# A unit of the rounded input and of its remainder takes 272 bytes in place of 264

**Profiler page.** How to read it: one execution, slowest core, us unless ns; L and a number is a source line. 1 busy time by engine, 2 the same in 40 slices (tenths; PEclk the granted TensorE clock), 3 DMA queues, 4 the chain that set the end, 5 groups by cost and what they waited for, 6 DMA issues and landing times.

```text
span 2965.2 us, 104418 instructions
## 1 busy us (share of the span) xinstructions
PE 2908.7 (98%) x45200; PEld 2065.8 (70%) x45200; DVE 2357.1 (79%) x4184; ACT 1388.4 (47%) x3107; POOL 1416.3 (48%) x1040
## 2 busy tenths in 40 slices
PE   8999999999999999999999999999999999999986
PEld 6877777777777777777777767777777777777731
DVE  6678788788888888888887888878888888888876
ACT  4654544544544445445445445444454454454410
POOL 5654544545545445445454454454454454554510
PEclk9999999999999999999999999999999999999975
DMA  4379999999999999999999999999999999999989
GB/s 144 134 224 285 279 284 284 280 281 280 286 281 281 286 277 285 278 282 287 277 283 284 281 284 282 284 278 283 277 287 282 279 287 278 283 287 277 284 238 304
DMA packets 122101, 809.13 MB, mean 273 GB/s; under 512 B 21574, under 2 KB 23622, under 8 KB 23622
## 3 DMA queue, kind: packets, MB, share of 16 engines
q1 hardware_dynamic: 121414, 808.03, 91.2%
q10 hardware_dynamic: 576, 0.02, 0.0%
HBM read 538.22 MB, written 269.75 MB: 272 GB/s over the span
## 4 chain that ended last, share of the span: by engine, by line
PE 95%; DMA 4%; SPq 0%; DVE 0%; ACT 0%; issue 0%; DVEq 0%; ACTq 0%
PE ps_conv L593 77%; PE ps_mix L611 15%; PE ps_mix L593 2%; DMA out_dram<-xres 1%; DMA out_dram<-xin 1%; DMA xin<-in_x_dram 1%; SPq L235 0%; DMA xres<-in_x_dram 0%; DVE xres L453 0%; PE ps_mix L629 0%; DMA box_scratch<-Y 0%; SPq L242 0%; PE ps_mix L634 0%; PE ps_mix L625 0%; DVE Y L398 0%; DMA Y<-in_L_conv_w_dram 0%
## 5 line engine op out<-in xcount | busy, mean ns | idle before, releaser
L308 POOL TENSOR_TENSOR lo<-xT,hi 128x1088 fp32r<-128x1088 f32 (+1 forms) x512 | 1149.7, 2272 | 503.3 <-PE ps_conv L593 487.4
L333 ACT ACTIVATE hi<-xT 128x1088 fp32r<-128x1088 f32 (+1 forms) x512 | 543.2, 1092 | 1234.0 <-DVE xT L435 1230.8
L593 PE MATMUL ps_conv<-hi,whi 32*128 32x512 f32 x11904 | 817.5, 417 | 4.2 <-ACT hi L333 3.2
L593 PEld LDWEIGHTS ps_conv<-hi,whi 32*128 32x128 f32 x11904 | 591.2, 186 | 303.1 <-ACT Y L350 193.6
L593 PE MATMUL ps_conv<-hi,wlo 32*128 32x512 f32 x11904 | 796.8, 408 | 0.0
L593 PE MATMUL ps_conv<-lo,whi 32*128 32x512 f32 x11904 | 791.9, 408 | 0.0
L453 DVE SCALAR_TENSOR_TENSOR xres<-ps_mix,ob,xres 128x1024 f32<-128x1024 f32 x496 | 614.0, 1280 | 119.7 <-PE ps_mix L611 105.2
L593 PEld LDWEIGHTS ps_conv<-lo,whi 32*128 32x128 f32 x11904 | 624.1, 186 | 122.0
L593 PEld LDWEIGHTS ps_conv<-hi,wlo 32*128 32x128 f32 x11904 | 614.8, 186 | 125.5
L316 POOL TENSOR_TENSOR wlo<-boxes,whi 128x160 fp32r<-128x160 f32 x512 | 260.1, 529 | 917.5 <-PE ps_conv L593 819.1
L508 DVE TENSOR_SCALAR Y<-ps_conv,cbias 128x512 f32<-128x512 f32 x496 | 349.8, 747 | 401.0 <-PE ps_conv L593 401.0
(11 more groups left out here) (68 smaller groups left out, 335.7 us busy)
## 6 DMA issues: line engine op xcount, KB each, us to landing
xin<-in_x_dram SPq DMA_DIRECT2D x256, 1024.0 KB, 5.2
xres<-in_x_dram SPq DMA_DIRECT2D x496, 512.0 KB, 7.4
out_dram<-xres SPq DMA_DIRECT2D x496, 512.0 KB, 5.8
xin<-in_x_dram SPq DMA_DIRECT2D x16, 512.0 KB, 9.9
out_dram<-xin SPq DMA_DIRECT2D x16, 512.0 KB, 10.7
boxes<-box_scratch SPq DMA_DIRECT2D x16, 80.0 KB, 1.9
box_scratch<-Y SPq DMA_DIRECT2D x1, 1120.0 KB
box_scratch<-Y SPq DMA_DIRECT2D x1, 160.0 KB
```

The lines of the kernel that those rows point to most:

```text
L308: nc.gpsimd.tensor_tensor(lo[:, G * a:G * z, 0:KW], xT[:, G * a:G * z], hi[:, G * a:G * z, 0:KW].bitcast(f32), ALU.subtract).then_inc(lo_d ...
L333: nc.scalar.activation(hi[:, G * a:G * z, 0:KW], xT[:, G * a:G * z], ACT.Copy).then_inc(hi_done, 1)
L593: last = mm(bank(c, par, mix), taps(w, c, par, r, s), windows(src, c, r, s), start=(k == 0), stop=(k == LAST))
```

**Old kernel.**

| | before |
|---|---|
| median of three runs | 2962.42 us |
| the profiled execution's own time | 2967.02 us |
| its span | 2965.2 us |
| TensorE, matmuls busy | 2908.7 us (98%) |
| VectorE busy | 2357.1 us (79%) |
| ScalarE busy | 1388.4 us (47%) |
| GpSimd busy | 1416.3 us (48%) |
| mean busy share of the 16 DMA engines, 700 to 1200 us | 0.94 |
| granted TensorE clock, 20 to 2700 us | 1.00 |
| chain that ended last | PE 95%, DMA 4% |

**Task.**

```python
xm = _dwconv(x, w7, b7, 3) + _dwconv(x, w5, b5, 2) + _dwconv(x, w3, b3, 1)
y = jnp.mean(xm, axis=(2, 3))
y = jax.nn.relu(y @ fc1_w.T + fc1_b)
y = jax.nn.sigmoid(y @ fc2_w.T + fc2_b)
x_se = xm * y[:, :, None, None]
out = jnp.einsum('nchw,oc->nohw', x_se, w1x1[:, :, 0, 0]) + b1x1[None, :, None, None]
return out + x
```

**Change tried.** A unit of hi and of lo gets two more words behind its second half (2 x 33 + 2 = 68 words, 272 bytes). The streams of the matmuls step by the new size, and the two writers address the two halves of each unit by a pattern of one more dimension. The two words are neither written nor read.

```diff
     SL = KW + 1
+    UP = 2 * SL + 2
...
-        hi = sb("hi", [P, U * G, SL], f32r)
-        lo = sb("lo", [P, U * G, SL], f32r)
+        hi = sb("hi", [P, U, UP], f32r)
+        lo = sb("lo", [P, U, UP], f32r)
...
+        def runs(tile, a, z):
+
+            return tile[:, a:z, 0:G * SL].rearrange("p u (g k) -> p u g k", g=G)[:, :, :, 0:KW]
+
...
-                    nc.gpsimd.tensor_tensor(lo[:, G * a:G * z, 0:KW], xT[:, G * a:G * z],
-                                            hi[:, G * a:G * z, 0:KW].bitcast(f32), ALU.subtract
+                    nc.gpsimd.tensor_tensor(runs(lo, a, z), xT[:, G * a:G * z].rearrange("p (u g) k -> p u g k", g=G),
+                                            runs(hi, a, z).bitcast(f32), ALU.subtract
                                             ).then_inc(lo_done, 1)
...
-                    nc.scalar.activation(hi[:, G * a:G * z, 0:KW], xT[:, G * a:G * z], ACT.Copy
-                                         ).then_inc(hi_done, 1)
+                    nc.scalar.activation(runs(hi, a, z), xT[:, G * a:G * z].rearrange("p (u g) k -> p u g k", g=G),
+                                         ACT.Copy).then_inc(hi_done, 1)
...
-            PER = U * G * SL
+            PER = U * UP
...
             def windows(src, c, r, s):
-                first = 2 * s * SL + (KW, 0, SL, 1)[r + 1]
-                return bass.AP(src, 32 * c * PER + first, [[PER, 32], [4 * SL, JW], [1, KW]])
+                first = s * UP + (KW, 0, SL, 1)[r + 1]
+                return bass.AP(src, 32 * c * PER + first, [[PER, 32], [2 * UP, JW], [1, KW]])
```

**Forecast.** The prediction took TensorE to bound the kernel where the change acts. Its terms summed to 0 us, plus about 2 us of gain as the mean of small hidden effects, giving 2960 us, range 2932 to 2972 us.

**Outcome.** Change in run time: -1.3%.

The kernel after takes 2925.09 us, the median of four runs (2923.74 to 2926.23); the kernel before, on the same chip beside it, takes 2964.09 us, the median of four runs as well (2960.24 to 2966.94). The ratio is 0.9869, with a 95% interval of 0.9852 to 0.9886: 39 us, or 1.3%, faster.

A forecast was written before the change was run, and what follows sets the result against it.

The forecast's parts named there:

- TensorE bounds every step, so only a faster stream can pay: Steady state: 9.17 us convolution and 1.90 us mixing a step, without gaps; a gain needs old positions that TensorE reads slower.
- A third of the slots change their remainder: TensorE's streams in a step: only a third of the 36 slots change their start modulo 16 bytes.
- A step looks even, therefore the start makes no difference: Convolution slots: two successive stretches of six take 1.50 us each, so no position was seen to be slower; 0 us.
- If the remainder costs, 3 ns a slot in twelve slots is 9 us: Convolution slots, faster case: 9 us less, 2953 us; faster by over 0.2% had chance 0.37.
- The writers stay off the path: ScalarE's two pieces take 2.2 of about 5.0 us, GpSimd's 4.5 of 8.0 us; no cost unless they nearly double.
- Slower by runs that meet on the same part of memory: Concurrent streams at the 544-byte step: 2 ns a slot, 18 us, 2980 us; slower by over 0.2% had chance 0.15.

**Why the prediction was wrong.**

The prediction gave 2960 us, most likely no change, with 2932 to 2972 us as its range. The kernel took 2925 us.

**The cause of the outcome.** A stream of sixteen runs of 128 bytes reads more slowly when its runs start off a multiple of 16 bytes. TensorE runs a step's convolution in 36 slots, each of four matmuls under way together; a slot has one of four row positions (r = -1, 0, 1, 2) and one of three unit positions (two outer and a middle one), which set where its stream starts. With units of 264 bytes the middle unit position started at remainder 8 for r = 0 and r = -1, six slots of the 36; units of 272 bytes put them at remainder 0, and each of these slots fell from 263 to 231 ns, while the chain that ended last was TensorE's in every step. Moving the start of the middle position alone onto the multiple, with the units left at 264 bytes and other values read, took the time from 2962.93 to 2910.56 us. Putting it back off the multiple, with the units at 272 bytes, gave 2958.15 us, which takes back 33 of the 39 us. With every stream on a multiple of 16 at 272 bytes, again reading other values than the convolution needs, the kernel took 2803.50 us, 122 us less than after the change, where the 18 slots still off, at 27 ns each over the rest, had foretold 124.

The Trainium skill, SBUF — State Buffer, in the section Specifications (TRN2), states 16-byte cachelines and a penalty for each access that crosses to a new line. The trace agrees with that here: a run of 128 bytes touches eight such pieces when it starts on one and nine when it doesn't, and the slots took 231 to 233 against 256 to 259 ns after the change. The same row says that at least two hits in a line are needed for full bandwidth. By that a run at remainder 8, with two values in its first and last piece, would be better off than one at remainder 4 or 12, which has a piece with a single value; no such order holds, as in the middle position remainder 8 took 263 ns and remainder 12 took 256 ns before the change, and 255 and 259 ns with units of 272 bytes and the middle position put back off the multiple. The measurement decides: all three remainders cost, in no steady order. That the ninth piece is what costs is an argument and was not isolated. By size it fits with runs 544 bytes apart, as 27 ns over sixteen runs are 1.7 ns a run, and four values of a stream at 230 ns for 512 take 1.8 ns. With runs 576 bytes apart (units of 288 bytes) it does not, as the same nine pieces cost only 7 to 9 ns a slot there.

**Point by point.**

- *TensorE bounds every step, so only a faster stream can pay.* Right: after the change the steps still follow without a gap, the convolution at 9.01 us in place of 9.17 and the mixing at 1.90 us as before.
- *A third of the slots change their remainder.* Right as a count, but it was not asked which of them come onto the multiple. It is half of them, and only these gained more than 4 ns: 32 ns each. The other half, r = 1 and r = 2, went from 12 to 4 and gained nothing (255.8 to 258.6 ns).
- *A step looks even, therefore the start makes no difference.* This is the step that failed, and the whole forecast hung on it. The step was not even: its slots took 238, 251, 256 and 263 ns by group. The evidence was two successive stretches of six slots of 1.50 us each, between pauses of the weight loads. By the starts in the trace these were slots 2 to 7 and 8 to 13, counted from 0, so not just the first pass of twelve, as the prediction had it, but its slots from the third on and two of the next pass. The row positions come in the order 0, 1, -1, 2, three slots each, so each stretch holds the same mix: two outer slots with r = 0 or -1, which start on the multiple, one middle slot at remainder 8, and three slots with r = 1 or 2, which start off the multiple. Any six slots in a row hold three and three in this way, and sum to nearly the same at any price of the remainder. The comparison was blind by its choice of stretches, and not only by its resolution of 50 ns. Compared slot by slot, the same trace of the kernel before had 263 beside 238 ns, and in that same step the matmuls of two neighbouring slots with r = 0 took 424 to 430 ns in the middle position and 393 to 400 ns in the outer one.
- *If the remainder costs, 3 ns a slot in twelve slots is 9 us.* The mechanism was named and mis-sized: it is 32 ns in six slots. 6 x 32 ns x 256 = 49 us, of which 39 were left in the time, since the slots with r = 1 or 2 rose by 3 to 5 ns, against 4 ns off the outer ones with r = 0 or -1.
- *The writers stay off the path.* Right: GpSimd's piece rose by 9 ns of 2272 and ScalarE's by 14 ns of 1092, and TensorE waited 3.6 us for ScalarE's in the whole run, in place of 3.2.
- *Slower by runs that meet on the same part of memory.* The forecast was 2 ns a slot and 18 us. The distance does count, but not with one sign. With the middle position on the multiple at both, 544 bytes between the runs took 14 us more than 528 (2925.09 against 2910.56 us); with it off at both, 544 took 6 us less (2958.15 against 2964.09). At 576 bytes, with every start on a multiple of 16, each slot took 241 ns in place of 231, and the kernel 2886.14 us in place of 2803.50. Whether runs meet on the same part of memory there, no run shows.

**What stays open.** The distance of the runs has an effect of its own that no single price describes. With the middle position on a multiple of 16, 528 bytes is 14 us quicker than 544. With the middle off, 544 bytes is 6 us quicker than 528, and with all streams on a multiple 16 us. Only three distances were tried, and no other placement of the tiles in memory. Why a start off the multiple costs 25 to 28 ns a slot at 544 bytes and 7 to 9 ns at 576 is open too.

**What to carry to other kernels.**

Where TensorE sets the pace and its moving operand is read in short runs, look at each run's start modulo 16 bytes: runs of 32 float32 values that started off a multiple cost 27 ns of a slot's 258 here, and two words of padding took it away for the streams that they moved onto one. Choose the padding by measurement among those that align, as units of 272 and of 288 bytes put the same streams on a multiple and differed by 83 us when all of them were on one (2803.50 against 2886.14 us). Before calling a stage even, compare instructions that differ in the property in question, one against one, and not sums that hold the same mix of both.

**What the runs showed of the hardware that was not expected.**

- The start of a run modulo 16 bytes moved a 32 x 512 matmul's duration from 387 to 414 to 420 ns and its slot from 231 to 256 to 259 ns, with four such streams under way on separate rows.
- The remainder 12 cost no less than 4 (256 and 251 ns before the change), and a start at a multiple of 32 bytes was no better than one at 16 modulo 32: with every stream on a multiple of 16 and units of 272 bytes, the outer slots took 230 to 231 ns and the middle ones 231 to 232.
- At 576 bytes between the runs a slot took 241 to 242 ns if it started on a multiple of 16, and 248 to 250 ns if it didn't; at 544 bytes 231 to 233 and 256 to 259 ns.
